# A backward scan and its predicated copy, cut into pieces of 256 columns through PSUM

### What is the reference?

```python
def rgcn_conv(x, src, dst, edge_type, W, root, bias):
    x_src = x[src]
    msg = jnp.zeros((src.shape[0], W.shape[2]), x.dtype)
    for r in range(NUM_RELATIONS):                       # 8
        msg = msg + jnp.where((edge_type == r)[:, None], x_src @ W[r], 0.)
    cnt = jnp.zeros((num_nodes, NUM_RELATIONS), x.dtype).at[dst, edge_type].add(1.0)
    norm = 1.0 / jnp.maximum(cnt[dst, edge_type], 1.0)
    agg = jax.ops.segment_sum(msg * norm[:, None], dst, num_segments=num_nodes)
    return agg + x @ root + bias
```

### What does the change do?

The backward scan writes pieces of 256 columns, from the last to the first, into one of two halves of a PSUM bank instead of `count` in SBUF. Each piece's start value is the last value of the piece before. The predicated copy follows piece by piece and takes its data from PSUM; its mask and its output stay in SBUF.

```diff
+TOTAL = 256
...
+        self.total_ps = small.rearrange("p (j k) -> p j k", j=2)
...
-            st(nc.vector.tensor_tensor_scan(count[:, ::-1], self.keep_ps[:, COLS:0:-1], count[:, ::-1],
-                                            self.start[:, 1, r:r + 1], ALU.mult, ALU.max))
-            st.wait()
-            st(nc.vector.copy_predicated(self.norm[:, :], self.mine.bitcast(U16), count[:, :]))
-            st.wait()
+            before = self.start[:, 1, r:r + 1]
+            for k in range(COLS // TOTAL):
+                a, z = COLS - (k + 1) * TOTAL, COLS - k * TOTAL
+                total = self.total_ps[:, k % 2, :]
+                st(nc.vector.tensor_tensor_scan(total[:, ::-1], self.keep_ps[:, z:a:-1], count[:, a:z][:, ::-1],
+                                                before, ALU.mult, ALU.max))
+                st.wait()
+                st(nc.vector.copy_predicated(self.norm[:, a:z], self.mine[:, a:z].bitcast(U16), total))
+                st.wait()
+                before = total[:, 0:1]
```

### What did one profiled run look like?

One profiled execution on the slowest core, in us unless ns is written; L12 is line 12 of the kernel. 1 busy time (PEld: TensorE's weight loads), 2 busy tenths in 40 slices (PEclk: granted clock), 3 DMA queues, 4 the chain that ended last, 5 costly groups with the idle time before them and its releaser, 6 DMA issues. The chain is left out here.

```text
span 18686.6 us, 200188 instructions
## 1 busy us (share of the span) xinstructions
PE 7742.4 (41%) x33299; PEld 6933.3 (37%) x33300; DVE 3706.0 (20%) x4254; ACT 2969.2 (16%) x13733; POOL 13494.9 (72%) x14187
## 2 busy tenths in 40 slices
PE   5443154544444444444444444444444444444443
PEld 2331144443333333333333333333333333333332
DVE  3226711111111111111112111111111111111113
ACT  2000211111111111111111111111111111111111
POOL 3773777777777777777774777777777777777775
PEclk9556555555555555555556555555555555555555
DMA  3222100000000000000003000000000000000001
GB/s 104 53 53 95 13 7 7 7 7 7 7 7 7 7 7 7 7 7 7 7 7 67 7 7 7 7 7 7 7 7 7 7 7 7 7 7 7 7 7 11
DMA packets 658339, 295.93 MB, mean 16 GB/s; under 512 B 351093, under 2 KB 627371, under 8 KB 656961
## 3 DMA queue, kind: packets, MB, share of 16 engines
q0 software_dynamic: 454720, 167.86, 8.3%
q1 hardware_dynamic: 202813, 124.51, 2.6%
q10 hardware_dynamic: 406, 0.09, 0.0%
HBM read 207.73 MB, written 87.17 MB: 16 GB/s over the span
## 5 line engine op out<-in xcount | busy, mean ns | idle before, releaser
L117 POOL DMA_INDIRECT l_rows<-table,l_idx x13282 | 12624.9, 951 | 4496.7 <-issue 4045.6
L1099 PE MATMUL l_ps<-l_rows,l_hot 128*128 x28160 | 6318.7, 375 | 136.2
L1099 PEld LDWEIGHTS l_ps<-l_rows,l_hot 128*128 128x128 f32 x28160 | 6138.1, 330 | 462.4 <-issue 462.4
L1068 ACT ACTIVATE l_rows<-l_rows,all_big 128x16 f32<-128x16 f32 x13282 | 2725.8, 293 | 13433.6 <-DMA l_rows<-table,l_idx 13433.3
L1096 PE MATMUL l_ps<-l_zero 1*128 1x128 bf16 x1760 | 457.9, 260 | 9311.2 <-issue 9273.9
L1096 PEld LDWEIGHTS l_ps<-l_zero 1*128 1x128 bf16 x1760 | 174.2, 99 | 9449.7 <-issue 9449.7
L1127 DVE TENSOR_TENSOR all_big<-all_big,l_ps 128x128 f32 x1760 | 506.7, 288 | 13630.9 <-PE l_ps L1099 13630.9
L1133 DVE TENSOR_TENSOR l_hot<-l_ps,all_local 128x1024 f32<-128x1024 f32 x1760 | 2125.3, 1218 | 50.4 <-issue 49.7
L117 POOL DMA_INDIRECT s_rows<-table,s_idx x832 | 785.5, 944 | 319.0 <-issue 253.1
L580 PEld LDWEIGHTS s_ps<-s_rows,s_hot 128*128 128x128 f32 x1792 | 381.3, 323 | 84.5 <-issue 84.3
L580 PE MATMUL s_ps<-s_rows,s_hot 128*128 x1792 | 412.4, 423 | 0.0
(11 more groups left out here) (184 smaller groups left out, 1566.0 us busy)
## 6 DMA issues: line engine op xcount, KB each, us to landing
l_rows<-table,l_idx POOLq DMA_INDIRECT x13282, 2.3
table<-midt_out SPq DMA_DIRECT2D x49, 512.0 KB
table<-x1t_out SPq DMA_DIRECT2D x48, 512.0 KB
table<-ed_out SPq DMA_DIRECT2D x48, 320.0 KB, 2.2
s_rows<-table,s_idx POOLq DMA_INDIRECT x832, 2.5
idx_d<-ed_typ SPq DMA_DIRECT2D x2, 3328.0 KB, 10.1
l_idx<-idx_d SPq DMA_DIRECT2D x208, 32.0 KB, 1.8
ed_typ<-in_edge_type_dram SPq DMA_DIRECT2D x2, 2912.0 KB
```

The lines of the kernel that those rows point to most:

```text
L117: pool.indirect_dma_start(out=out[:, j, :], out_offset=None, in_=table, in_offset=bass.IndirectOffsetOnAxis(ap=idx[:, j:j + 1], axis=0)).t ...
L1068: last = nc.scalar.activation(at, at, ACT.Copy, scale=env.big0[:, bass.ds((i * RING + b) * SPAN + j, 1)])
L1099: last = nc.tensor.matmul(sums[g % 2][:, bass.ds((v % GROUP) * FEAT, FEAT)], hot[:, g % 2, j, :], rows[:, bass.ds(v // GROUP, 1), :].rearr ...
```

### How fast was the old version?

| what | us |
|---|---|
| time, median of 3 runs (18629.35 to 18687.77) | 18633.02 |
| span of the profiled execution | 18686.6 |
| GpSimd busy in that span | 13494.9 |
| TensorE matmul busy | 7742.4 |
| TensorE weight load busy | 6933.3 |
| VectorE busy | 3706.0 |
| ScalarE busy | 2969.2 |

### Faster or slower?

Run time stayed within half a per cent, up by 0.27%.

The kernel after took 18738.57 us (median of 11 runs) against 18686.82 us for the kernel before (median of 11): a ratio of 1.0027, with a 95% interval of 1.0014 to 1.0039. It is slower by about 0.3%. The times of both kernels fall on two levels some 55 us apart, so a median of few runs can sit on either one: before, 4 runs lie at 18629 to 18633 us and 7 at 18686 to 18692; after, 4 at 18684 to 18689 and 7 at 18738 to 18744. Like against like, the change costs 52 us on the lower level (medians 18633.2 before, 18685.5 after) and 53 us on the upper one (18687.8 and 18740.9).

What follows compares the result with a forecast made beforehand. GpSimd's gathers were taken to set the first layer's pace; 52 us won there, TensorE 78 us later and 36 us of slack at the ring gave 18633 + 42 = 18675 us, range 18615 to 18715.

Steps and rivals of the forecast that it cites:

- The path: First layer: GpSimd's gain ends in a wait at the ring's gather 833; 42 us lost there stay to the end.
- GpSimd's gain: GpSimd's gathers held up by the copy: some 6.5 of 8.3 us won, about 52 us over eight relations.
- The slack: At the ring's gather 833: first block freed at 2765 us, GpSimd there at about 2801, so 36 us.
- The pieces: VectorE's norm: 26 pieces take about 31 us against 21.7, 9.7 us more, some 78 us over eight relations.
- 18633 + 42 = 18675: Whole kernel: 18633 us plus the 42 us by which GpSimd goes on later at the ring, 0.2% slower.
- The way to the other side: Ring doesn't hold GpSimd, or pieces cost far less: 52 us stay won, near 18580 us; chance of faster 0.10.

### Why the prediction missed its range, and what was right in it

The main cause of the loss is one wait. The gathered rows go into a ring of 13 blocks of 64 gathers, 832 in all, and gather 833 needs the first block that TensorE frees; that place is called the gate here. VectorE's pieces lengthened the norm by 91 us; TensorE, which starts only behind the norm, freed the first block 90 us later; and GpSimd, which sets the layer's pace, stood 104.4 us at the gate and went on 53 us later than before. With the gate opened two spans (128 steps) earlier and all else of the change kept, the wait was gone and the layer, from its first gather to the next layer's, took 8508.7 us, against 8613.7 with the change and 8561.8 before it; the same earlier gate without the change gave 8559.8.

**The path.** The prediction said that GpSimd's gain, from gathers that no longer stand behind the long copy, is taken back at the ring, and that the norm's longer time, less the slack there, stays to the end. This was right in every step that the traces can show: the gate opened when TensorE had done 1152 matmuls, the layer had no second wait for a block, and the 53 us at the gate came out as 52 at the layer's end.

**The slack.** This is how long before the change the first block had been free when GpSimd came for it. It was put at 36 us from two counts, of matmuls done and of gathers done. The gate moved by 90 us, GpSimd's next gather by 53: the slack was 37.

**The pieces.** A piece was reckoned at 0.70 us of scan, 0.43 of copy and 0.08 of gaps, 78 us over the eight relations; they took 0.762, 0.442 and 0.07, which makes 91. The scan was the term that was too small: its price had been extended from a scan of 128 columns over 8 partitions out of SBUF. Writing to PSUM is little of it, as with the pieces put into SBUF the scan still took 0.750 us; what the rest is due to, no run separates. A line through the scans of 256 and of 512 columns (762 and 1296 ns, measured with pieces of either size) gives 2.09 ns a column and about 0.23 us fixed, and one through the copies (442 and 725 ns) 1.11 ns a column and 0.16 us fixed; drawn on to 6656 columns they give 14.1 and 7.5 us, and the long scan and copy took 14.08 and 7.53. The Trainium skill, VectorE: DVE Perf Modes, section "The TRN2 errata — SBUF-src ops pay a fixed extra latency per instruction", puts the measured fixed term of VectorE's copies within SBUF at about 150 cycles, by its 0.96 GHz an estimate of 156 ns. The 159 ns fixed of the copy here lie near that, though its data come from PSUM; the scan's 228 ns lie above it.

**GpSimd's gain.** Put at 52 us, it was 51: gather 833 could have started at 1074 us behind the first one and not at 1125. The size was right, but its reason, that the copy's data come from PSUM, is not shown to be what brought it: with the pieces' data put back into SBUF GpSimd came to the gate at 1074 us as well, and none of its gathers happened to start within a copy. Nor did the gain shorten the layer. Lifting a stall from the engine that sets the pace is worth nothing where the same change pushes back what feeds that engine free blocks.

**The step that failed: the sum "18633 + 42 = 18675".** Its first term, the time before, was a median of three runs that lay on the lower of two levels: with eleven runs the kernel before took 18686.82 us, 54 us more. That alone puts the measured 18738.57 us above the range of 18615 to 18715; on the eleven runs' median the same sum gives 18729. Which level a median of three fell on was chance: two of its runs were on the lower one, and four of the eleven. The three times, 18629, 18633 and 18688 us, already showed the two levels, and the span of the profiled execution, 18686.6 us, lay on the upper one, but the range had been spread around the lower. The second term, 42 us, should have been 52 to 53, by the scan's price; as a share, the 0.27% measured stands beside the 0.2% that was forecast. What makes the two levels stays open.

**The way to the other side** that the prediction named, that the ring does not hold GpSimd and some 52 us are won, is what came with the first block freed two spans earlier: about 50 us less than before on either level. Its condition did not hold in the kernel as it is.

### What carries over to other kernels?

Before an engine that sets the pace is made faster, look for what it will run into: count, from the trace of before, when it reaches the next buffer and when that buffer comes free, and set the slack against both shifts of the change. Cutting a scan and its copy into pieces costs their fixed price for each piece; here 26 pieces a relation cost 11.4 us more than the long scan and copy, 13 of twice the size 5.5 us more, and since each step waits for the one before, the second buffer overlapped nothing. And look at every single time before trusting a median of three: if they fall on two levels, forecast the difference, and say on which level.

### What did the runs show of the hardware that was not expected?

**Most of the step between the two levels lies at the kernel's start.** In an early stage, before anything that the change touches, the same 196 matmuls, half of them of 512 columns and half of 128, took 133.6 us in the profiled run of before, on the upper level, and 85.1 us in that of after, on the lower. The groups by line of before, then of after (mean in ns):

```profile
L336 PE MATMUL ed_mul_ps<-ed_mix,ed_x_turned 128*128 128x512 f32 x196 | 133.6, 785 | 40.9 <-ACT ed_x_turned L279 40.6
```

```profile
L337 PE MATMUL ed_mul_ps<-ed_mix,ed_x_turned 128*128 128x512 f32 x196 | 85.1, 520 | 47.0 <-ACT ed_x_turned L280 46.6
```

GpSimd's first gather of the first layer comes 48 us earlier in the second case. In the four other kernels that were run, whose profiles are all on the upper level, the same matmuls took 133.6 us too, and that gather came 1.5 to 5.8 us later than in the first case. From 100 to 150 us the granted clock stands at 1.00 in both traces, 2.4 GHz, with TensorE busy for 50.0 and 49.9 us of the 50, yet 99 matmuls fit in one and 172 in the other. The rows do not say why, and no run here tests it.

**A stalled gather waits out more than one VectorE instruction.** In the kernel before, a gather that began 0.34 us into the long copy ended only behind the compare that followed it, 9.24 us later, though 0.03 us lay between copy and compare; a gather that had begun 0.39 us ahead of the last such copy kept its 0.94 us. The Trainium skill, SBUF — State Buffer, section "Who interferes with whom", says that a VectorE instruction with two SBUF inputs contends with a GpSimd instruction that reads SBUF, and its section "SBUF: two separate sides" that the one that starts first holds the shared ports for its whole instruction. The long copy, with mask and data in SBUF, agrees: 9.24 us, against 0.94. With at most one input in SBUF, as here with the copy's data in PSUM, the same page expects no contention, and the timeline of the kernel with pieces of 512 columns agrees: 64 of its gathers started within such a copy, and 60 of them kept 0.94 or 0.95 us. The other four, of 2.26 to 2.29 us, had begun in the last copy of a relation and ran into the compare behind it. One that kept its length:

```profile
1870.93 0.72 DVE L987 COPY_PREDICATED all_big<-all_big,l_ps 128x512 f32<-128x512 uint16 x1
1871.08 0.95 POOL L118 DMA_INDIRECT l_rows<-table,l_idx  x1 [0.30 <-issue]
```

In the other direction the rule is not borne out here: with the pieces in SBUF all 208 copies started 0.07 to 0.56 us into a gather of 0.94 us, and each took 0.45 us, where a copy out of PSUM took 0.44.
